# TensorE's signals in the last edge stage of a graph network: by a drain behind each group instead of by its last product

## The edit

In the last edge stage each group of back transposes, each group of forward transposes and each sum of picks no longer gives its semaphore with its last product. A `drain` instruction of TensorE is put behind the group, and that one increments the semaphore. Two further edge stages call `back_pe` without the new argument and stay as they are.

```diff
-        def back_pe(e, b, nh, psB, s, scan, B, O_):
+        def back_pe(e, b, nh, psB, s, scan, B, O_, drained=False):
...
-            ins.then_inc(B.of(0), 1)
+            (e.drain() if drained else ins).then_inc(B.of(0), 1)
...
                     for k in range(3):
-                        ins = e.matmul(bank(4 + j % 2), part[k][:, n, :], pk.OH[j % 2][:, n, :],
-                                       start=(n == 0 and k == 0), stop=(n == NBLK - 1 and k == 2))
+                        e.matmul(bank(4 + j % 2), part[k][:, n, :], pk.OH[j % 2][:, n, :],
+                                 start=(n == 0 and k == 0), stop=(n == NBLK - 1 and k == 2))
                 if s == pk.M - 1:
-                    ins.then_inc(pk.picked.of(0), 1)
+                    e.drain().then_inc(pk.picked.of(0), 1)
...
-                        back_pe(e, i - 5, 1, [bank(3), bank(7)], s1, scan, B, O_)
+                        back_pe(e, i - 5, 1, [bank(3), bank(7)], s1, scan, B, O_, drained=True)
...
                         for c in range(CB):
-                            ins = e.transpose(bank(k % 3)[:, c * P:(c + 1) * P], G[k % NR][:, c, :], ident[:, :])
-                        ins.then_inc(T.of(0), 1)
+                            e.transpose(bank(k % 3)[:, c * P:(c + 1) * P], G[k % NR][:, c, :], ident[:, :])
+                        e.drain().then_inc(T.of(0), 1)
```

## What the kernel has to compute

```python
def _L3_gnn_ref(x, W, b, edge_index):
    src, dst = edge_index
    x_i, x_j = x[dst], x[src]
    feat = jnp.concatenate([x_i, x_j - x_i], axis=-1)
    msg = feat @ W.T + b
    out = jax.ops.segment_max(msg, dst, num_segments=x.shape[0])
    return jnp.where(jnp.isfinite(out), out, 0.0)
```

## The kernel as it stood

| | |
|---|---|
| median of 3 runs | 6438.65 us |
| profiled execution, own time | 6432.56 us |
| its span | 6430.7 us |
| mean granted TensorE clock, whole span / last edge stage | 0.813 / 0.90 |
| last edge stage (5370 to 6360 us): TensorE, VectorE, ScalarE, GpSimd busy | 802.61, 598.37, 433.68, 613.71 of 990.00 us |
| picks (L2045), in the stage | 2323 products recorded, 602.2 us busy |
| back transposes (L1327), in the stage | 784 products, 126.7 us busy |
| forward transposes (L2063), in the stage | 656 products, 109.5 us busy |

### Profiler output for the unedited kernel

One profiled execution on the slowest core, in us unless ns is written; L12 is line 12 of the kernel. 1 busy time (PEld: TensorE's weight loads), 2 busy tenths in 40 slices (PEclk: granted clock), 3 DMA queues, 4 the chain that ended last, 5 costly groups with the idle time before them and its releaser, 6 DMA issues.

```text
span 6430.7 us, 82509 instructions
## 1 busy us (share of the span) xinstructions
PE 4346.0 (68%) x23074; PEld 3178.9 (49%) x23151; DVE 4205.1 (65%) x10605; ACT 3611.0 (56%) x12387; POOL 4280.0 (67%) x3819
## 2 busy tenths in 40 slices
PE   1766666666666666537777773577777764888885
PEld 1666666556666665424454542344454442444443
DVE  3877777777777777656777774466666655666665
ACT  0767666666666666525666662455555543444443
POOL 3688888888888888746666663566666634666663
PEclk7877777777777777768888896789989986999997
DMA  6766676766666766535666662455555532444443
GB/s 172 191 166 166 165 171 168 169 164 167 165 165 167 168 171 165 99 90 151 168 167 168 171 169 92 135 173 174 172 177 171 173 100 75 137 129 134 137 129 93
DMA packets 610804, 978.22 MB, mean 152 GB/s; under 512 B 103812, under 2 KB 320042, under 8 KB 609818
## 3 DMA queue, kind: packets, MB, share of 16 engines
q1 hardware_dynamic: 375674, 617.42, 30.0%
q0 software_dynamic: 234656, 355.35, 27.0%
HBM read 664.65 MB, written 307.73 MB: 151 GB/s over the span
## 4 chain that ended last, share of the span: by engine, by line
POOL 28%; PE 19%; issue 17%; DVE 13%; another core or an unknown queue 12%; ACT 6%; DMA 4%; POOLq 0%; DVEq 0%; SPq 0%; ACTq 0%
POOL tab L1071 16%; POOL arena L1089 11%; PE PS L2045 5%; DVE arena L1356 3%; PE PS L1532 3%; DVE arena L1436 3%; PE PS L1809 3%; DMA tab<-arena 2%; PE PS L1327 2%; POOL arena L1111 1%; ACT arena L1876 1%; DVE arena L1829 1%; DVE arena L1843 1%; PE PS L1787 1%
## 5 line engine op out<-in xcount | busy, mean ns | idle before, releaser
L1369 POOL DMA_INDIRECT arena<-T,srcI x2112 | 2046.4, 969 | 1332.8 <-issue 561.6
L1071 POOL DMA_INDIRECT tab<-arena x784 | 1275.7, 1627 | 252.7 <-issue 225.3
L1356 DVE TENSOR_TENSOR_SCAN arena<-arena,PS 128x512 f32<-128x512 bf16 x588 | 749.9, 1275 | 634.9 <-remote 393.3
L1336 ACT ACTIVATE arena<-PS 128x512 f32<-128x512 f32 x588 | 347.8, 592 | 1166.5 <-remote 843.7
L1089 POOL DMA_INDIRECT arena<-T,srcI x784 | 809.8, 1033 | 275.8 <-issue 248.9
L806 PE MATMUL PS<-arena 128*128 128x128 f32 x1568 | 308.5, 358 | 672.2 <-ACT arena L1018 670.3
L1436 DVE TENSOR_SCALAR arena<-PS,nodeid 128x512 bf16<-128x512 f32 x908 | 628.1, 740 | 153.1 <-remote 111.5
L2045 PE MATMUL PS<-arena 128*128 128x512 bf16 x2323 | 602.2, 408 | 88.9 <-DVE arena L1436 50.0
L806 PEld LDWEIGHTS PS<-arena 128*128 128x128 f32 x1568 | 265.5, 256 | 711.4 <-ACT arena L1018 708.7
L1532 PE MATMUL PS<-arena 128*128 128x396 bf16 x2800 | 570.6, 361 | 31.6 <-issue 24.3
L787 PE MATMUL PS<-We,arena 65*128 65x256 f32 x1568 | 506.9, 406 | 84.1 <-issue 74.2
(11 more groups left out here) (293 smaller groups left out, 10570.9 us busy)
## 6 DMA issues: line engine op xcount, KB each, us to landing
H<-arena SPq DMA_DIRECT2D x784, 256.0 KB
arena<-keepR SPq DMA_DIRECT2D x294, 256.0 KB
arena<-sF SPq DMA_DIRECT2D x98, 512.0 KB
arena<-wF SPq DMA_DIRECT2D x98, 512.0 KB
arena<-dF SPq DMA_DIRECT2D x98, 512.0 KB
arena<-T,srcI POOLq DMA_INDIRECT x2896
arena<-in_ea64T SPq DMA_DIRECT2D x98, 256.0 KB
arena<-S SPq DMA_DIRECT2D x98, 256.0 KB
```

The lines of the kernel that those rows point to most:

```text
L1071: e.indirect_dma_start(out=tabs[k % KT], out_offset=at_rows(iA[b % 10][:, c:c + 1]), in_=X2[b % 3][:, c, :], in_offset=None, compute_op=AL ...
L1356: ins = e.tensor_tensor_scan(s[b % n][:, h, :], kR[g % 6][:, h0:h0 + CB * P], src[h], s[(b - 1) % n][:, h, CB * P - 1:CB * P] if b else in ...
L1369: e.indirect_dma_start(out=dst[:, c, :], out_offset=None, in_=T_tab, in_offset=at_rows(srcI[:, CB * b + c:CB * b + c + 1])).then_inc(gs.of ...
```

## Forecast, written ahead of the run

The prediction took TensorE's stream as the bound in the last edge stage: 6439 us, minus 230 us of waits recovered, plus 118 us for 392 drains, gives 6327 us, range 6200 to 6530 us.

## On the chip

Run time went up by 3.7%.

The changed kernel takes 6673.13 us (median of 8 runs, 6651.59 to 6694.35) against 6438.95 us of the kernel before in the same session (6426.9 to 6445.32): a ratio of 1.0366, 95% interval 1.0346 to 1.0385. It is 234 us slower.

A forecast was written before the change was run, and what follows sets the result against it.

The forecast's parts named there:

- the other side: Rival: TensorE finishes its products late, so drains wait as long; nothing returns, 6557 us; chance of slower by over 0.2% 0.34.
- TensorE's own order of work as the bound: Last edge stage: where nothing stalls, TensorE's order sets 3.47 us per batch, 680 us for 196 batches.
- 310 us lost: Last edge stage: some 310 us of its 990 us are lost in waits, much of it from late-looking TensorE signals.
- the 230 us that I entered: Last edge stage: 230 of the 278 us of VectorE waits taken as recovered by signals given at once.
- The price of a drain: TensorE, last edge stage: 0.3 us estimated for lost overlap and restart at each of 392 drains, 118 us added.
- Late signals as 278 us that hold VectorE: Last edge stage: VectorE waits with no releaser found, 166.0 + 111.5 = 278 us, read as TensorE's signals arriving late.
- the rows with no releaser found: Profile rows of VectorE's waits, 166.0 + 111.5 = 278 us, for which no releaser was found.
- the backlog behind the late ones: TensorE, last edge stage: backlog behind late signals that two drains per batch would prevent, supporting 230 us recovered.

## Afterwards

### Why the prediction was wrong

The change puts a drain of TensorE behind each of 392 groups of products in the last edge stage and lets the drain give the signal. The forecast was 6327 us; the kernel took 6673 us, 234 us more than before. **The main cause of the loss:** a drain makes TensorE run empty and start again, 0.34 to 0.36 us each, 392 times, 130 to 140 us; and the drain of the back transposes right behind the spread (the product that lays the row of source indices over the partitions, once in six batches) keeps TensorE from 15 products that come next while the reports of its products are held back, some 100 us more. With the drains kept and the signals given by the products again, the kernel was still 230 us slower, so the signals had no part in it. With the gathers left out, which takes the late reports away, the drains cost 140 us. With only the 33 drains behind a spread taken out, 112 of the 234 us came back. The range given, 6200 to 6530 us, was said to span both sides, yet the forecast's own time for the other side, 6557 us, lay outside it.

- **TensorE's own order of work as the bound, at 3.47 us for a batch.** Right for a turn without a spread. Without the gathers six batches take 22.2 us, 3.70 us each, with the engine busy 616 of 620 us, since the turn of the spread takes longer; that makes 725 us for the stage and not 680. Wrong as what the stage could come down to: the forecast called 310 us lost. GpSimd issues a gather every 1.25 us at best (6014.24, 6015.49; in the changed kernel no two start less than 1.24 us apart), and 656 of them take 820 us. At most 990 - 820 = 170 us could come back, less than the 230 us that I entered.
- **The price of a drain, estimated at 0.3 us, 118 us in all.** Nearly right: 0.34 us from the trace (a turn of 4.14 us instead of 3.47, with two drains), 0.34 from the run with only forward groups and picks drained (66 us for 196), 0.36 from the pair without gathers. The Trainium skill, "TensorE: Matmul & The Clock Gate", section "Single matmul latency", gives a lone bf16 product at full clock 398 cycles beside its columns, 166 ns. The trace agrees with 0.16 us by which a group outlasts its pitch, though the end of a product is modelled there; the other half of the price I put down to the restart.
- **Late signals as 278 us that hold VectorE, 230 of them to be won back.** The lateness was seen rightly: VectorE began its comparison 3.8 us after the spread's end on average, and begins 1.1 us after it with the drains. (The spread that the forecast reads at 6109.60 begins at 6109.09, the row being its second half; the signal's lateness, from its end, is 8.4 us all the same.) But the 278 us were only the rows with no releaser found. VectorE's idle time ahead of its comparisons is 130 us before and 125 us after, ahead of its scan 257 and 476 us: earlier signals did not give it back.
- **"With TensorE emptied twice in each batch, the backlog behind the late ones cannot build up."** This is the step that failed. There was no backlog of TensorE's making: with GpSimd's gathers left out the late reports vanish, with the drains or without, and the kernel without drains takes 232 us less at a granted clock of 1.00. A drain did not prevent such a hold, it waited for it: four transposes were over by 6014.00 and their drain ended at 6018.2. Nothing net came back, where I had entered 230 us.
- **The way to the other side, 6557 us, that the drain waits as long as the reports do.** That is what happened, but it was priced with the fixed cost alone. It is right for half of the change: forward groups and picks drained alone cost 66 us, and their long drains (median 4.1 us) nothing on top; that the kernel before pays for the same lateness by waits is my reading. It left out that before, TensorE worked through a hold. Behind the spread it had 15 picks and eight transposes to do; with a drain there it waits for nothing but its own report, and goes on partly at half clock (15 picks in 5.10 us, 3.40 for 14 where the drain is left out). The back groups alone cost 164 us, 98 more than as many other drains. The granted clock, 0.88 in the middle of the changed stage and 0.92 in that of the kernel before and of the one without this drain, is part of it: by the busy time of TensorE, 890 us against 850, I estimate some 40 us for slower products and the larger rest for standing still. No run sets the two apart.

How the gathers hold the reports back stays open. The runs show that the holds need the gathers, and the trace of the changed kernel that 52 of 63 long drains end one to two microseconds after the last gather of a run, when GpSimd in turn waits for TensorE; leaving the gathers out takes GpSimd's work and the DMA traffic away together, and they were not tried singly. The Trainium skill, "Perfetto Trace Analysis", section "Tensor Engine Instruction (MATMUL, LD_WEIGHTS)", says that the profile's end of a product is an estimate and that its semaphore goes up only once PSUM has acknowledged the last write. The trace agrees that the two can be far apart, 4.2 us at 6014.00; whether the acknowledgement is what was late, no run here shows.

### What to carry to other kernels

A signal that comes late is one question, what makes it late another: before putting a drain in, find out whether the signal alone or the completion behind it is late, since a drain turns a late completion into idle time of the engine that had other work. Where TensorE's stream is full, as here, count 0.35 us for each drain, and keep drains away from places where ready products stand next in order. Take the floor of a stage from every engine's own pitch, the gathers' too, before crediting a wait as recoverable. And add up all rows of a wait before comparing two kernels: a row alone can shrink because its wait is booked under another releaser.

### What the runs showed of the hardware

- TensorE's completion reports can be held back for 4 to 8 us while further products go through (6127.83 to 6131.99, 6110.18 to 6118.57 us in the kernel before); in this stage this was seen only with GpSimd's gathers running, and a drain waits for the report (4.2 us at 6014.00).
- A drain on TensorE costs 0.34 to 0.36 us in a full stream, by three independent readings, and it makes no difference whether it or the last product gives the signal (6661.82 and 6673.13 us).
- Around a pause of TensorE of 4 us the granted clock falls to half for a stretch (0.50 from 6017.5 to 6023.5 us, 11 picks in 4.49 us); without gathers it is 1.00 in the whole stretch read (5440 to 6060 us), with the drains or without.
